# Reordering the first four pairs of a CIN tower: layer 0 of the second pair whole and early, row transfers on two queues, tile loads behind them

**Profiler page.** One profiled execution on the slowest core, in us unless ns is written; L12 is line 12 of the kernel. 1 busy time (PEld: TensorE's weight loads), 2 busy tenths in 40 slices (PEclk: granted clock), 3 DMA queues, 4 the chain that ended last, 5 costly groups with the idle time before them and its releaser, 6 DMA issues.

```text
span 675.2 us, 9853 instructions
## 1 busy us (share of the span) xinstructions
PE 626.6 (93%) x3838; PEld 267.0 (40%) x3840; DVE 597.3 (88%) x315; ACT 118.0 (17%) x254; POOL 427.4 (63%) x262
## 2 busy tenths in 40 slices
PE   7786989995979999999999999999999999999997
PEld 3454545553323433343334333343334333342424
DVE  1576599993869999999999999999999999999992
ACT  0201102020221120213021120213020220210101
POOL 6778878788888888888888888888881000000000
PEclk9899899999899999999999999999999999999998
DMA  5658365429052909373573819283664719091200
GB/s 185 180 144 275 108 196 176 143 57 316 12 129 50 336 16 292 97 252 137 144 250 91 297 34 299 63 277 111 177 218 120 263 60 316 13 321 59 63 12 1
DMA packets 59732, 106.20 MB, mean 157 GB/s; under 512 B 15921, under 2 KB 28065, under 8 KB 59698
## 3 DMA queue, kind: packets, MB, share of 16 engines
q1 hardware_dynamic: 31298, 70.86, 29.3%
q10 hardware_dynamic: 20208, 32.75, 17.2%
q0 software_dynamic: 8192, 2.11, 3.4%
HBM read 72.42 MB, written 2.10 MB: 110 GB/s over the span
## 4 chain that ended last, share of the span: by engine, by line
PE 54%; DVE 17%; issue 9%; ACTq 8%; DMA 6%; ACT 3%; POOL 2%; SPq 1%; DVEq 0%
PE banks L742 32%; DVE prod L499 11%; ACTq L326 8%; PE banks L640 7%; PE banks L715 5%; DVE prod L510 5%; PE banks L621 4%; DMA yrep<-y 4%; POOL emb L206 2%; PE banks L761 2%; PE banks L650 2%; DVE zt L533 1%; DMA xrep<-x_scratch 1%; ACT squares L339 1%; ACT h L418 1%
## 5 line engine op out<-in xcount | busy, mean ns | idle before, releaser
L499 DVE TENSOR_TENSOR prod<-xrep,yrep 128x2048 f32<-128x2048 f32 x207 | 460.4, 2283 | 17.3 <-DMA yrep<-y 13.3
L206 POOL DMA_INDIRECT emb<-in_table,rows_sb x256 | 426.4, 1666 | 77.8 <-issue 77.6
L742 PE MATMUL banks<-prod,w_sb 128*64 128x512 f32 x1664 | 382.5, 600 | 17.2 <-DVE prod L499 16.4
L742 PEld LDWEIGHTS banks<-prod,w_sb 128*64 128x64 f32 x1664 | 115.2, 138 | 245.3 <-issue 211.0
L715 PE MATMUL banks<-prod,w_sb 128*64 128x256 f32 x768 | 93.0, 390 | 13.4 <-DVE prod L510 12.4
L715 PEld LDWEIGHTS banks<-prod,w_sb 128*64 128x64 f32 x768 | 54.5, 139 | 48.8 <-DVE prod L510 16.1
L510 DVE TENSOR_TENSOR prod<-xrep,banks 128x2048 f32<-128x2048 f32 x24 | 53.4, 2280 | 22.1 <-PE banks L690 22.1
L339 ACT ACTIVATE squares<-banks 128x512 f32<-128x512 f32 x112 | 57.8, 601 | 67.3 <-PE banks L621 67.3
L640 PE MATMUL banks<-squares,w_sb 128*64 128x512 f32 (+1 forms) x288 | 64.8, 550 | 2.5 <-ACT squares L350 2.5
L510 DVE TENSOR_TENSOR prod<-xrep,yrep 128x2048 f32<-128x2048 f32 x24 | 53.6, 2282 | 6.7 <-DMA yrep<-y 6.7
L533 DVE TENSOR_REDUCE zt<-y 128x32 f32<-128x512 f32 (+1 forms) x48 | 32.5, 678 | 13.8 <-ACT y L412 8.0
(11 more groups left out here) (45 smaller groups left out, 102.5 us busy)
## 6 DMA issues: line engine op xcount, KB each, us to landing
xrep<-x_scratch SPq DMA_DIRECT2D x120, 512.0 KB, 6.9
yrep<-y ACTq DMA_DIRECT2D x104, 256.0 KB, 7.7
emb<-in_table,rows_sb POOLq DMA_INDIRECT x256
xrep<-x_scratch SPq DMA_DIRECT2D x16, 256.0 KB, 4.5
yrep<-y ACTq DMA_DIRECT2D x24, 128.0 KB
x_scratch<-emb SPq DMA_DIRECT2D x52, 32.0 KB
w_sb<-in_w ACTq DMA_DIRECT2D x2, 512.0 KB, 5.5
feat<-zt SPq DMA_DIRECT2D x46, 16.0 KB
```

The lines of the kernel that those rows point to most:

```text
L206: nc.gpsimd.indirect_dma_start(emb[slot][:, j * DIM:j * DIM + DIM], None, table, bass.IndirectOffsetOnAxis(ap=rows_sb[:, JS * p + j:JS * p ...
L499: nc.vector.tensor_tensor(prod[t % RING][:], xr[:, t:t + 1, :].to_broadcast([P, SS, COLS]), yr[:], ALU.mult).then_inc(prod_ready, 1)
L742: mm = nc.tensor.matmul(to[UNITS * c:UNITS * c + UNITS, :], w[:, t, s, :], prod[t % RING][:, s, HALF * c:HALF * c + HALF], start=(t == 0 a ...
```

**Old kernel.**

| what | before |
| --- | --- |
| median of 3 runs | 676.59 us (675.68 to 677.32) |
| the profiled execution | 676.97 us, span 675.2 us |
| TensorE busy (matmul) | 626.6 us, 93% |
| VectorE busy | 597.3 us, 88% |
| GpSimd busy | 427.4 us, 63% |
| ScalarE busy | 118.0 us, 17% |
| VectorE product `prod<-xrep,yrep` | 207 of 2283 ns |
| VectorE and TensorE busy, 230 to 270 us | 39.43 and 39.63 of 40 us |
| VectorE and TensorE busy, 30 to 90 us | 40.51 and 48.77 of 60 us |
| DMA engines' mean share, 50 to 70 us | 0.71, 244 GB/s |
| `xrep<-x_scratch`, 512 KB | issue to landing 6.9 us (median) |
| `yrep<-y`, 256 KB | issue to landing 7.7 us (median) |

**Reference program.**

```python
e = jnp.stack([tbl_0[ids[:, 0]], ..., tbl_31[ids[:, 31]]], axis=1)     # (1024, 32, 16)
x0 = xk = e
for W in (W0, W1, W2):                                               # (32, 32 or 64, 64)
    xk = relu(jnp.einsum('bmd,bhd,mhk->bkd', x0, xk, W))
    outs.append(jnp.sum(xk, axis=2))
z = jnp.concatenate(outs, axis=1)                                    # (1024, 192)
h = jnp.concatenate([z, dense_ctx], axis=1)                          # (1024, 208)
h = jnp.maximum(h @ W_top1 + b_top1, 0.0)
h = jnp.maximum(h @ W_top2 + b_top2, 0.0)
y = h @ W_top3
```

**Patch.** Pair 1 no longer has its layer 0 in halves: its sums, squares and weighing stand at the same places in layer 2 of pair 0 as those of pairs 2 and 3 in the pair before them, and `spread` stands ahead of the last four contractions of layer 2 rather than behind the first of them. In pair 0, the second half's `spread` stands one contraction earlier, and the warm-up matmuls ahead of layer 0 are four instead of eight. Of the four transfers of a `replicate`, ScalarE issues those of s = 0 and SyncE those of s = 1 for the `yrep2` of pairs 0 to 2 and the `yrep1` of pair 3. SyncE then waits until these rows have landed before it issues the tile loads of a pair to come; pair 1's tiles are loaded in halves. Sums of pair 4 stand ahead of the last contraction of layer 2 of pair 2, and the rest of its layer 0 one tile earlier in layer 1 of pair 3. Some reductions over the dimensions stand later. GpSimd adds the row offsets of pairs 1 to 15 after the gathers of pair 0 instead of in their middle.

```diff
@@ -177,6 +177,19 @@
 
+        def replicate(engine, dst, src, arrived, some=range(SS), c=None):
+
+            src = src[:]
+            pitch = src.ap[0][0]
+            width = HALF if c is None else 2 * CCOLS
+            at = 0 if c is None else width * c
+            for s in some:
+                for g in range(2):
+                    to = HALF * g if c is None else HALF * c + width * g
+                    engine.dma_start(dst[:, s, to:to + width],
+                                     bass.AP(src.tensor, src.offset + (UNITS * g + 32 * s) * pitch + at,
+                                             [[pitch, 32], [0, 4], [1, width]])).then_inc(arrived, 16)
+
         block = ctx.enter_context(nc.Block())
@@ -192,6 +205,8 @@
                 if p == 1:
+                    pool.wait_ge(ids_in, 16)
+                    rows_of(slice(JS, BATCH // QUADS), rows_ready)
                     pool.wait_ge(rows_ready, 1)
@@ -200,9 +215,6 @@
                 for j in range(JS):
-                    if p == 0 and j == JS // 2:
-                        pool.wait_ge(ids_in, 16)
-                        rows_of(slice(JS, BATCH // QUADS), rows_ready)
                     nc.gpsimd.indirect_dma_start(
@@ -226,34 +238,43 @@
 
-            def load_xrep(slot, quarter, par, readers=None):
+            def load_xrep(slot, quarter, par, readers=None, some=range(TS)):
 
                 for c in range(2):
                     sp.wait_ge(x_stored[slot][c], stored(slot, quarter))
                 sp.nop(nofuse=True)
-                for t in range(TS):
+                for t in some:
                     if readers is not None:
                         sp.wait_ge(prod_ready, readers(t))
                     src = x_dram[slot:slot + 1, 4 * t:4 * t + 4, :].to_broadcast([32, 4, COLS])
                     sp.dma_start(xrep[par][:, t, :], src).then_inc(xrep_in[par][t], 16)
 
-            def load_first(c, arrived):
-                sp.wait_ge(gathered[0][c], GATHERED)
-                store_chunk(0, c, True)
-                sp.wait_ge(x_stored[0][c], 16)
+            def load_half(p, c):
+                sp.wait_ge(x_stored[p][c], 16)
                 for t in range(TS):
-                    src = x_dram[0:1, 4 * t:4 * t + 4, HALF * c:HALF * c + HALF].to_broadcast([32, 4, HALF])
-                    sp.dma_start(xrep[0][:, t, HALF * c:HALF * c + HALF], src).then_inc(arrived[t], 16)
-
-            def load_during(i, n, halved=False):
+                    src = x_dram[p:p + 1, 4 * t:4 * t + 4, HALF * c:HALF * c + HALF].to_broadcast([32, 4, HALF])
+                    sp.dma_start(xrep[p][:, t, HALF * c:HALF * c + HALF], src).then_inc(
+                        xrep_in[p][t] if c else xrep_first[t], 16)
+
+            def store_half(p, c):
+                sp.wait_ge(gathered[p][c], GATHERED)
+                store_chunk(p, c, True)
+
+            def half_rows2(p, c):
+
+                sp.wait_ge(relued[1] if c else relued1_half, p + 1)
+                if p >= 2:
+                    sp.wait_ge(prod_ready, first2(p - 2) + TS)
+                replicate(sp, yrep2[p % 2], y[1], yrep2_half[c], (1,), c)
+
+            def load_during(i, n):
 
 
                 p, _, _, par, _ = pair(i, n)
                 _, slot1, quarter1, _, _ = pair(i, n + 1)
                 _, slot2, quarter2, _, _ = pair(i, n + 2)
                 before = first2(p - 1)
-                load_xrep(slot1, quarter1, 1 - par,
-                          (lambda t: before + TS // 2 + t // 2 + 1) if halved else (lambda t: before + t + 1))
+                load_xrep(slot1, quarter1, 1 - par, lambda t: before + t + 1)
                 store_x(slot2, quarter2)
@@ -277,13 +298,35 @@
             sp.dma_start(back_sb[:], back).then_inc(w0_in, 16)
-            load_first(0, xrep_first)
-            load_first(1, xrep_in[0])
-            store_x(1, 0, True)
-            load_xrep(1, 0, 1)
-            store_x(2, 0, True)
-            for n in range(1, 1 + HALVED):
-                load_during(0, n, True)
+            for c in range(2):
+                store_half(0, c)
+                load_half(0, c)
+            for c in range(2):
+                store_half(1, c)
+                half_rows2(0, c)
+
+            sp.wait_ge(yrep2_half[1], REPLICATED)
+            for c in range(2):
+                load_half(1, c)
+            store_half(2, 0)
+            half_rows2(1, 0)
+            store_half(2, 1)
+            half_rows2(1, 1)
+            sp.wait_ge(yrep2_half[1], REPLICATED * 2)
+            load_xrep(2, 0, 0, lambda t: first2(0) + TS)
+            store_x(3, 0)
+            load_xrep(3, 0, 1, lambda t: first2(1) + TS, range(TS // 2))
+            for c in range(2):
+                half_rows2(2, c)
+            sp.wait_ge(yrep2_half[1], REPLICATED * 3)
+            load_xrep(3, 0, 1, lambda t: first2(1) + TS, range(TS // 2, TS))
+            sp.wait_ge(relued[0], HALVED + 1)
+            replicate(sp, yrep1[1], y[0], yrep1_in[1], (1,))
+            store_x(0, 1)
+            sp.wait_ge(yrep1_in[1], REPLICATED)
+
+            load_xrep(0, 1, 0, lambda t: first2(2) + TS // 2 + t // 2 + 1)
+            store_x(1, 1)
             load_features(0)
@@ -315,46 +358,30 @@
...
-            def half_layer0(p, c):
-                act.wait_ge(layer0_done, p)
-                act.wait_ge(gathered[p][c], GATHERED)
-                nc.scalar.activation(own[:, CCOLS * c:CCOLS * c + CCOLS], emb[p][:, CCOLS * c:CCOLS * c + CCOLS],
+            def first_layer0(c):
+                act.wait_ge(gathered[0][c], GATHERED)
+                nc.scalar.activation(own[:, CCOLS * c:CCOLS * c + CCOLS], emb[0][:, CCOLS * c:CCOLS * c + CCOLS],
                                      ACT.Square).then_inc(own_squared if c else own_half, 1)
                 for q in range(QUADS):
-                    act.wait_ge(sums_ready, SQ * p + QUADS * c + q + 1)
+                    act.wait_ge(sums_ready, QUADS * c + q + 1)
                     nc.scalar.activation(by_halves(squares[:])[:, :, q // 2, c, q % 2, :],
                                          sums[q].rearrange("p (k x) -> p k x", k=SUMS),
                                          ACT.Square).then_inc(squared, 1)
-                act.wait_ge(layer0_done if c else layer0_half, p + 1)
-                if p:
-
-                    act.wait_ge(reduced[0], p)
-                    act.wait_ge(spread_done, p + 1)
+                act.wait_ge(layer0_done if c else layer0_half, 1)
                 at = 2 * CCOLS * c
                 nc.scalar.activation(y[0][:, at:at + 2 * CCOLS], acc[0][:, at:at + 2 * CCOLS],
                                      ACT.Relu).then_inc(relued[0] if c else relued0_half, 1)
@@ -375,7 +402,8 @@
                     act.wait_ge(prod_ready, first1(p - 2) + TS)
-                replicate(yrep1[par], y[0][:], yrep1_in[par])
+
+                replicate(act, yrep1[par], y[0], yrep1_in[par], (0,) if isinstance(p, int) and p == SPREAD else range(SS))
 
@@ -388,7 +416,7 @@
                     act.wait_ge(prod_ready, first2(p - 2) + TS)
-                replicate(yrep2[p % 2], y[1][:], yrep2_half[c], c)
+                replicate(act, yrep2[p % 2], y[1], yrep2_half[c], (0,), c)
 
...
@@ -444,19 +472,16 @@
             for c in range(2):
-                half_layer0(0, c)
-            for c in range(2):
-                half_relu1(0, c)
-            for c in range(2):
-                half_layer0(1, c)
-            relu2(0)
-            for p in range(1, HALVED):
+                first_layer0(c)
+            for p in range(HALVED):
                 for c in range(2):
                     half_relu1(p, c)
                 squares_of(0, p + 1)
                 relu0(0, p + 1)
+                if p + 1 == HALVED:
+                    squares_of(0, HALVED + 1, (0,))
                 relu2(p)
-            squares_of(0, HALVED + 1)
+            squares_of(0, HALVED + 1, (1,))
             relu0(0, HALVED + 1)
@@ -513,9 +538,12 @@
                 for u in range(TS // 2):
-                    if p == 0 or c == 0:
+                    if p < 2 or c == 0:
                         for t in (2 * u, 2 * u + 1):
-                            dve.wait_ge(xrep_first[t] if p == c == 0 else xrep_in[p % 2][t], 16 * (p // 2 + 1))
+                            if p < 2 and c == 0:
+                                dve.wait_ge(xrep_first[t], 16 * (p + 1))
+                            else:
+                                dve.wait_ge(xrep_in[p % 2][t], 16 * (p // 2 + 1))
                     half_products(first1(p) + TS // 2 * c, u, c, xrep[p % 2], rows(p, c), HALF)
@@ -566,20 +594,13 @@
                 made.then_inc(mlp_free if q == QUADS - 1 else w0_step, 1)
-            half_layer1(0, 0, {})
-            half_layer1(0, 1, {1: ((0, 0),)})
-            half_layer2(0, 0, {2: ((1, 0),)})
-            half_layer2(0, 1, {})
-            half_layer1(1, 0, {1: ((0, 1),), 2: ((2, 0),)})
-            half_layer1(1, 1, {})
-            half_layer2(1, 0, {2: ((1, 1),)})
```

(82 more changed lines are left out.)

**Effect.** Change in run time: -3.2%.

The changed kernel took 655.27 us (median of 4 runs, 654.22 to 664.48) against 676.96 us before (4 runs): the ratio is 0.968, with a 95% interval of 0.965 to 0.970, so 3.2% faster. The profiled execution took 654.22 us.

A forecast was written before the change was run, and what follows sets the result against it. The prediction took VectorE's idle gaps at the head as never won back, VectorE and TensorE later running side by side. Gains of 6, 5, 5.5, 4 and 4 us, together 24.5 us off 676.96, gave 652.5 us, range 645 to 664.

The forecast's parts named there:

- VectorE's standing time at the head is never won back: First pairs: VectorE and TensorE later run side by side almost without a gap, so VectorE's loss at the head stays lost.
- Pair 0's rows: VectorE's 6.70 us gap, ended by a row transfer of 11.13 us: transfer comes near 4.5 us, 6 us won.
- Pair 1's layer 0 taken whole and early: 6.86 us gap at pair 1: layer ends some 11 us earlier, but TensorE then delays VectorE; 5 us won.
- Pair 3's rows: 8.99 us gap, ended by a row transfer of 9.89 us: falls to about 3.5 us, 5.5 us won.
- The waits for reductions: VectorE's 3.06 us wait and two of over 1 us mostly go because the reductions stand later: 4 us won.
- Pair 4's layer 0 one tile earlier: 4.29 us gap at pair 4 goes as its layer 0 is one tile earlier: 4 us won.
- The fewer warm-up matmuls: Start of the kernel: they win nothing, since TensorE waits for the squares behind them.
- The strongest way to the other side: Held tile loads land too late for three pairs, costing VectorE 10 us each: about 682 us; chance of slower 0.05.

**Why the prediction was right, and where it missed.**

It was forecast that VectorE's gaps in the first four pairs would shrink by 24.5 us without any being opened elsewhere, which gave 652.5 us; measured were 655.27 us, so 21.7 us. That VectorE's standing time at the head is never won back is borne out: from pair 0's first product to pair 4's the time fell by 21.7 us (170.4 to 148.7) and the span by 23.2 us, with the busy time unchanged within 0.9 us. Below, a gap is a stretch in which VectorE stands idle, the rows are the `yrep` transfers that bring a layer's result to the next products, and the tile loads are the `xrep` transfers of a pair to come.

**The main cause: row transfers are no longer issued behind tile loads.** With only the transfers put back to their old order the kernel took 668.58 us instead of 655.27, so the changed transfers are worth 13 us of the 21.7 (17 us from pair 0's first product to pair 4's in the profiled executions, 165.8 against 148.7 us). With all rows on ScalarE's queue and tile loads that wait only until the layer is rectified, not until the rows have landed, the kernel took 659.02 us: putting the loads no earlier than the first row gives back 9.6 of the 13 us. Pair 1's tile loads are also halved there, and no run tells the two apart. In the kernel with the old transfers a row transfer with eight 512 KB loads ahead of it took 10.90 us from issue to landing; in the changed kernel the same 128 KB transfers take 3.0 to 3.7 us (medians of the two queues), as its table of DMA issues has them:

```profile
yrep<-y SPq DMA_DIRECT2D x12, 128.0 KB, 3.0
yrep<-y ACTq DMA_DIRECT2D x12, 128.0 KB, 3.7
```

The traces fit that the loads already issued ahead of a row slow it: the last 128 KB row took 8.09 us with three 512 KB loads issued ahead of it, 9.98 us with four, 11.13 us with six and 10.90 us with eight. The wait for the landing is not needed: without it and with the rows on two queues the time was 655.02 us. With the rows on one queue it was 658.28 us with the wait and 659.02 us without, which is not a difference clear of noise. Two queues thus have two small effects, 3 to 4 us together: the last row is issued 1.3 us earlier, ahead of the loads, and ScalarE is free for the next pair's squares 0.88 us earlier (1.64 instead of 2.52 us of issuing), which shows at the starts of pairs 1 and 2. The Trainium skill, "DMA: Bandwidth & Descriptors", section "Issuing engines are not separate DMA queues", says that transfers started by different engines interleave on the same 16 DMA engines and that starting them from several "will only save the time on the sequencer it takes to initiate the DMA"; these runs agree, with 0.88 us of ScalarE's time per set of rows.

**The order of work.** Alone, with the old transfers, it is worth 8 us (676.8 to 668.6 us; 5 to 13 us by the interval, and 4.6 us from pair 0's first product to pair 4's in the profiled executions). The forecast added the parts up; the runs show that they lean on each other. Made earlier, pair 1's rows fell among pair 2's loads and a gap of 6.71 us opened that neither the kernel before nor the changed one has. The transfers' part is larger for that reason than the two gaps (6 and 5.5 us, so 11.5) that were credited to it.

Step by step, each term against its gap:

- Pair 0's rows, 6.70 us gap, 6 us forecast: all of it went.
- Pair 1's layer 0 taken whole and early, 6.86 us gap, 5 us forecast: the gap fell by 5.1 us to 1.75 us, and what is left ends with a contraction, as forecast. But with this layer put back in halves the gap was 4.91 us and the kernel lost only 2.3 us (657.60 us). So some 2 us of the 5.1 came from the rows arriving in time. Before, TensorE stood idle for 4.22 us in pair 0's row gap, and its granted clock was 0.50 in the 4 us behind it: two steps on the way to pair 1's first product took 3.68 and 1.94 us, where at the upper level they take 1.95 and 1.17 us. The 2.5 us of difference is a cost of the late rows that the forecast did not count.
- Pair 3's rows, 8.99 us gap, 5.5 us forecast: mis-sized, 3.3 us won. The 4.51 us that the forecast took from the transfer that met fewer loads run from the issue of the last of four. The set of four, 1 MB, was issued from 141.53 us and the product started at 150.10 us, 8.6 us later, with no tile load beside it; a gap of 5.67 us stays.
- The waits for reductions, 4 us forecast: the four of before (1.53, 1.25, 1.24 and 3.06 us) came down to one of 0.35 us, but 1.76 us of waiting for TensorE opened ahead of pair 2, so 5 us were won.
- Pair 4's layer 0 one tile earlier, 4.29 us gap, 4 us forecast: this is the step that failed. The gap is 3.65 us, 0.6 us won. Layer 0 is rectified at 164.08 us, 4.3 us ahead of the end of pair 3's layer 1 (168.4 us), where before it was 2.9 us ahead, and the four 256 KB transfers need more than that, 7.9 us from their first issue to the product. The two waits are one chain: with the old places of this layer and of the reductions the kernel took 660.20 us, with gaps of 2.84 and 5.42 us. So the step and the reduction behind it are worth 4.9 us together, not the 7 that their two gaps promised.

The sum of the five is 20.7 us (6.7 + 5.1 + 3.3 + 5.0 + 0.6), of the 24.5 forecast. To the 21.7 us it lacks the moved reduction (0.6 us) and small differences; the other 1.5 us of the 23.2 us of span lie behind pair 4's first product. That the total came within 3 us is in part luck: the terms for pair 3's rows and pair 4's layer 0 were 5.6 us too large, the other three gave 1.8 us more than forecast, 1.0 us came from outside the five, and the terms did not hold each by itself.

The last gap is also a lesson in reading. The profile names TensorE as its releaser. Yet the first product of pair 4 needs only the buffer of the fifth tile of pair 3, and after 163.26 us TensorE contracted five tiles of 1.72 us each, so that buffer was free some 5 us before 172.05 us. The row transfers were issued from 164.11 us for 3.34 us, and the product started 7.9 us after the first issue. In the five kernels that treat pair 4's work as this one does (all transfers as before; pair 1's layer 0 in halves; rows on one queue; no wait for the landed rows; one queue and no such wait) the same gap is 3.84, 4.17, 4.44, 4.77 and 4.10 us and is put down to the rows, and the product starts 7.3 to 8.2 us after the first issue. That it is the rows here too is argued, not shown.

The fewer warm-up matmuls won nothing, as forecast: the first product started at 23.34 us, before at 23.25 us. And no held tile load came too late: no gap in the head of the changed kernel ends with one. The strongest way to the other side, held tile loads that land too late for three pairs and give 682 us, did not come about.

**What to carry to other kernels.**

When a small transfer that an engine waits for and large prefetches go through the same DMA engines, issue the small one first; a wait for its landing added nothing here once the order was right, and splitting the rows over two queues paid 3 to 4 us, in part because the issuing engine had other work behind them. Moving a stage earlier moves its transfers too: ask which loads it will meet there, since here the new order of work brought only 5 to 8 of 21.7 us until the loads were put behind the rows. Price a set of transfers from its first issue to the last landing, not from the last issue, and price neighbouring waits on one chain together, as closing one can open the next. Where an engine is left idle by a late transfer, look at its granted clock behind the gap too: here TensorE's lost another 2.5 us.

**What the runs showed of the hardware.**

- The same 128 KB row transfer took 3.0 to 3.7 us (medians) from issue to landing with no tile load issued ahead of it, also where loads were issued right behind it (2.7 to 4.2 us), 8.09 us as the fourth of four issued beside loads, and 10.90 us with eight 512 KB loads issued from 3.6 us ahead, although loads and rows were on different queues.
- The Trainium skill, "DMA: Bandwidth & Descriptors", section "Queues, rings and completion order", says that each DMA engine takes turns between the queues packet by packet. By that, a small transfer on ScalarE's queue would not have to wait until all loads on SyncE's queue are through. The runs show that it is nevertheless slowed about threefold (10.90 us against medians of 3.0 and 3.7); what share of the 10.90 us is the taking of turns and what share is loads already under way was not separated.
- Issuing four row transfers kept ScalarE's queue 2.52 us at the least. With tile loads in flight it took up to 3.50 us (3.42 us in the kernel before, 3.38 and 3.50 us with the old transfers). But it also took 3.31 us for pair 4's set in the kernel before, with no tile load in flight and nothing issued by SyncE, and 4.61 us for pair 3's set with the rows on one queue and the loads held, where SyncE issued four 32 KB stores beside it. So the tile loads are not the only cause; what sets the amount was not separated.
- After 4.22 us without a matmul TensorE's granted clock was 0.50 (the level of 1.2 GHz) in the 4 us that followed, and 16 matmuls of 128x256 took 3.68 us instead of 1.95 us at 1.00.
